# Where the turn of a unit's outputs stands among the maxima, in the first attention of a two-layer kernel

## The chip, the cores and the metric

The kernel runs on one core of one Trainium2 chip. The metric is the device time in microseconds (us) of one execution. The engines are TensorE (PE in the profile, its weight loads PEld), VectorE (DVE), ScalarE (ACT), GpSimd (POOL) and the DMA queue of SyncE (SP). Each runs its own instructions in order, and they meet through semaphores.

## The reference

Two layers, each an attention and a mixture of experts with adaptive layer norms, on 1024 tokens of width 256. The change touches the attention of the first layer alone:

```python
h = _layernorm(x, axis=-1) * (1 + ca) + sa
q = (X @ Wq).reshape(B, S, 32, 8).transpose(0, 2, 1, 3)     # 32 query heads of width 8
k = (X @ Wk).reshape(B, S, 8, 8).transpose(0, 2, 1, 3)      # 8 key heads, 4 query heads share one
v = (X @ Wv).reshape(B, S, 8, 8).transpose(0, 2, 1, 3)
...
weights = jax.nn.softmax(scores, axis=-1)
out = jnp.einsum('bhqk,bhkd->bhqd', weights, v)
return out @ Wo
```

## The kernel before

The function `attention0_heads` works through 16 **units** (`UNITS`). A unit is one group of 4 query heads that share a key head, with one half (512) of the queries. Each unit has 8 **steps** (`STEPS`, numbered `kt` 0 to 7), one for each 128 keys. So there are 128 steps, and three engines share them.

- **TensorE** computes the scores of a step, keys in the partitions and queries in the free dimension, in two pairs of heads (`scores`, L714). It multiplies the probabilities of the step but one before with the values (`values`, L728), into one PSUM bank that collects a unit. And it works ahead: the row maxima that the softmax of a later unit subtracts need the scores the other way round, queries in the partitions. These are products of a **block** each, 128 queries by 512 keys of one head (`max_blocks`, L703), 32 blocks for a unit (`BLOCKS`), four for each step, taken a unit and ten blocks ahead.
- **VectorE** reduces each of these block products to its maxima (`find_max`, L894). With the last block of a unit it makes the negated maxima of the unit in two parts (`split_max`, L903 to L911), which TensorE folds into the queries of that unit (`spread_q_max`, L684 and L687, at step 6 of the unit before).
- **ScalarE** takes the exponentials of the scores (L869), and copies out of PSUM: the spread queries (L799), the repeated keys (L821), and at the end of step 1 the collected outputs of the unit before (`values_out`, L805).

The block products go through a **ring** of two places in PSUM: place 0 is a pair of banks (4 and 5), place 1 is bank 6 (`MAX_BANKS`, `MAX_SIZE`). Entries alternate between the two places. So an entry in place 0 holds two blocks (a **double** here) and one in place 1 holds one (a **single**). TensorE may fill a place once VectorE has read the entry two before (`m_bank` waits on `max_free`). Four blocks a step in entries of 2 and 1 give steps of three kinds, by a table that `m_until` makes once: double, single, double; single, double, single; and single, double.

TensorE writes a step in this order: at `kt` 3 the product that spreads the queries of two units on (`spread_q`, L676), at `kt` 6 `spread_q_max`, at `kt` 1 of units 2, 4, 6 and 8 the repeated keys of a later group (`keys`, L669); then the first maxima entry, the first pair of scores, the second entry, the second pair of scores, the value products, and the third entry where the step has one.

Each unit's outputs have to be **turned**, tokens into the partitions: four transposes (`turn`, L737) into one place of the ring, from the copy `ac_ot` that ScalarE made. VectorE takes the reciprocal of the sums and multiplies (`outputs`, L919 and L921). The turn takes a place of the ring like a maxima entry, in the order of both engines, and so moves the kinds of the entries behind it by one. Here it stands at the head of step 4, ahead of everything in it (`TURN_STEP = 4`), for the unit before; in the last unit, which has no maxima left, at the head of step 3 (`TURN_LAST`). The turn of the last unit follows its last value products.

Behind the last unit's turn of the unit before, TensorE turns the first half of the tokens (`ao.turn`), multiplies by the output weights (`ao.product`), and turns in the first part of the following norm (`NormPart`, `token_banks`).

Of the kernel before, what the change touches and what calls it, by code (L numbers as in the profile page):

```python
# [25 lines left out]
GQ = HEADS // KV_HEADS  # L26
# [469 lines left out]
def attention0_heads(nc, chip, att, norm, T_BANKS, M_BANKS):  # L496
# [4 lines left out]
    UNITS, STEPS = KV_HEADS * NH, NJ  # L501
    LEAD = 10
# [3 lines left out]
    SCALE = float(DH) ** -0.5  # L506
    BLOCKS, BLOCKS_Q = GQ * NJ, GQ * NH
    SCORE_BANKS, MAX_BANKS, MAX_SIZE, PVB = (0, 2), (4, 6), (2, 1), 7
    QA_STEP, QB_STEP, TURN_STEP = 3, 6, 4
    TURN_LAST, OUT_TURN, OUT_PRODUCTS = 3, 4, 6  # L510
    ao = att.output
    with ExitStack() as ctx:
        qT, krep, vall, repq_r, id_r, out, kk = att.qT, att.krep, att.vall, att.repq_r, att.id_r, att.output.out, att.kk
# [17 lines left out]
        def group_of(u):  # L531
            return u // NH, u % NH
# [49 lines left out]

        m_place = {}

        def m_until(blocks):

            taken = []
            done = m_until.blocks
            while done < min(blocks, UNITS * BLOCKS):
                n = len(m_place)  # L590
                size = min(MAX_SIZE[n % 2], BLOCKS - done % BLOCKS)
                m_place[done] = n, size
                taken.append(done)
                done += size
            m_until.blocks = done
            return taken

        m_until.blocks = 0
        lead_blocks = m_until(BLOCKS + LEAD)
        step_blocks = {}  # L600
        for u in range(UNITS):
            for kt in range(STEPS):
                if kt == TURN_STEP and u:
                    m_place["turn", u - 1] = len(m_place), 1
                step_blocks[u, kt] = m_until(BLOCKS + LEAD + GQ * (u * STEPS + kt + 1))
        m_place["turn", UNITS - 1] = len(m_place), 1

        def turn_step(u):
            return TURN_LAST if u == UNITS - 1 else TURN_STEP

        def maxima_of(u):

# [7 lines left out]
        def _(pe):  # L620
# [138 lines left out]
            spread_q_max(0)  # L759
            for u in range(UNITS):  # L760
                for kt in range(STEPS):
                    if kt == turn_step(u) and u:
                        turn(u - 1)
                    if kt == REP_STEP and ("rep", u // NH + 3) in s_place and u % NH == 0 and u // NH + 3 >= KREPS:
                        keys(u // NH + 3)
                    if kt == QA_STEP and u + 2 < UNITS:
                        spread_q(u + 2)
                    if kt == QB_STEP and u + 1 < UNITS:
                        spread_q_max(u + 1)
                    blocks = step_blocks[u, kt]  # L770
                    tile = 1
                    for x in blocks[0:1]:
                        max_blocks(x)
                        tile = (x + m_place[x][1] - 1) % 2
                    scores(u, kt, 0, 1 - tile)
                    for x in blocks[1:2]:
                        max_blocks(x)
                        tile = (x + m_place[x][1] - 1) % 2
                    scores(u, kt, 1, 1 - tile)
                    if u == UNITS - 1 and kt == OUT_TURN:  # L780
                        pe.wait_ge(max_free, m_place["turn", u - 1][0] + 1)
                        ao.turn(pe, 0, T_BANKS)
                    if u == UNITS - 1 and kt >= OUT_PRODUCTS:
                        ao.product(pe, 0, kt - OUT_PRODUCTS, M_BANKS)
                    values(u * STEPS + kt - LAG)
                    for x in blocks[2:]:
                        max_blocks(x)
            ao.done(pe, 0)
            norm.turn_in(pe)
# [85 lines left out]
        @block.vector  # L875
        def _(dve):
            order = Order(dve, order_sem)

            def join(k):

                t, half = JOBS[k]
                dve.wait_ge(score_free, s_place["job", k][0] + 1)
                nc.vector.scalar_tensor_tensor(qT[:, t, half * HALF:(half + 1) * HALF],
                                               hi[:, k % 2, :].bitcast(F32), lane[:, 0:1],
                                               ps[:, SCORE_BANKS[s_place["job", k][1]], :],
                                               ALU.mult, ALU.add).then_inc(job_done, 1)

            def find_max(x):
                u, p = divmod(x, BLOCKS)
                n, size = m_place[x]  # L890
                bank = MAX_BANKS[n % 2]
                flat = part[:, u % 2]
                dve.wait_ge(max_full, n + 1)
                nc.vector.tensor_reduce(flat[:, p:p + size], ps[:, bank:bank + size, :], AX.X, ALU.max)\  # L894
                    .then_inc(max_free, 1)
                if p + size == BLOCKS:
                    split_max(u, n + 1)

            def split_max(u, found):

                dve.wait_ge(max_free, found)
                halves = part[:, u % 2].rearrange("p (x n t) -> p x t n", n=NH, t=2)
                order.link(nc.vector.tensor_reduce(nm[:, u % 2].rearrange("p j (h t) -> p (j h) t", t=2), halves, AX.X,  # L903
                                                   ALU.max, negate=True))
                if u >= 2:
                    dve.wait_ge(score_full, s_place["qb", u - 2][0] + 1)
                by_pair = m4q[:, u % 2].rearrange("p q (t h) r -> p q h t r", t=2)
                negated = nm[:, u % 2].rearrange("p j (h t) -> p j h t", t=2)
                hi = by_pair[:, :, :, :, M_HI]
                order.link(nc.vector.tensor_copy(hi, negated))  # L910
                nc.vector.tensor_tensor(by_pair[:, :, :, :, M_LO], negated, hi.bitcast(F32), ALU.subtract)\  # L911
                    .then_inc(m_ready, 1)

            def outputs(u):
                g, qh = group_of(u)
                n, _ = m_place["turn", u]
                dve.wait_ge(max_full, n + 1)
                turned = ps[:, MAX_BANKS[n % 2], :].rearrange("p (q h r) -> p q h r", q=4, h=GQ)
                order.link(nc.vector.reciprocal(rinv[:, u % 2], turned[:, :, :, DH]))  # L919
                cols = out[:, qh * 4:(qh + 1) * 4, g * (GQ * DH):(g + 1) * (GQ * DH)]  # L920
                nc.vector.tensor_tensor(cols.rearrange("p q (h d) -> p q h d", h=GQ), turned[:, :, :, 0:DH],  # L921
                                        rinv[:, u % 2].unsqueeze(3).to_broadcast([P, 4, GQ, DH]), ALU.mult)\
                    .then_inc(max_free, 1)

            nc.vector.memset(m4[:].bitcast(mybir.dt.uint32), 0).then_inc(zeroed, 1)
            dve.wait_ge(zeroed, 1)
            for k in range(2 * NH):
                join(k)
            for i, x in enumerate(lead_blocks):
                find_max(x)  # L930
                if i in AT_JOB:
                    join(AT_JOB[i])
            for u in range(UNITS):
                for kt in range(STEPS):
                    if kt == turn_step(u) and u:
                        outputs(u - 1)
                    for x in step_blocks[u, kt]:
                        find_max(x)
            ao.keep_hi(dve, nc.vector.tensor_copy, 0, T_BANKS)
            ao.keep_lo(dve, 0, T_BANKS)  # L940
            ao.residual(dve, 0, M_BANKS)
            norm.stats(dve)
            outputs(UNITS - 1)
# [1359 lines left out]
def two_adaln_layers_kernel(nc: bass.Bass, x, c0, wmod0, wq0, wk0, wv0, wo0, router0, router_bias0, experts0,  # L2303
                            c1, wmod1, wq1, bq1, wk1, bk1, wv1, bv1, wo1, bo1, router1, router_bias1, experts1,
                            ident, rep_q, rep_k, lanes, tri, out):
    with ExitStack() as ctx:
        chip = Chip(nc, ctx)

        with ExitStack() as stage:
# [3 lines left out]
            with ExitStack() as inner:  # L2313
                att = Attention0(nc, chip, inner, wq0, wk0, wv0, output, rep_q, rep_k, lanes)
                with ExitStack() as start:
                    mod = Modulation(nc, chip, start, 0, c0, wmod0)
                    first_load(nc, chip, x, ident, (mod, att), att)
                    pair = PairTiles(chip, start)
                    parts = [NormPart(nc, chip, NormTiles(chip, start, half, pair=pair), 0, 0, 1, half,
                                      (2 * half, 2 * half + 1), (6, 7) if half else (4, 5), inverts=2 * half)  # L2320
                             for half in range(NH)]
                    first_norm(nc, chip, parts, att, mod)
                parts = [NormPart(nc, chip, tiles[0], 0, 3, 4, 0, (5, 6), (7, 4)),
                         NormPart(nc, chip, tiles[1], 0, 3, 4, 1, (1, 3), (1, 3))]
                attention0_heads(nc, chip, att, parts[0], (4, 5), (6, 4))

# [91 lines left out]
```

## Time and profile before

| what | us |
|---|---|
| median of 3 runs | 1128.55 |
| the runs, lowest and highest | 1123.95, 1129.16 |
| the profiled execution, its own time | 1129.26 |
| span of the profiled execution | 1127.5 |
| first attention, its 16 units in the trace | about 75 to 457 |

| engine | busy us in the whole span | busy, 218 to 434 us |
|---|---|---|
| TensorE matmul | 1056.5 (94%) | 198.8 of 216 |
| VectorE | 796.8 (71%) | 181.4 of 216 |
| ScalarE | 606.1 (54%) | 161.3 of 216 |

The first table has the times as measured from outside, the span is what the profiler saw from the first to the last instruction; 1.8 us lie around it. The second table shows that the stretch of the attention has other shares than the whole. A busy share of TensorE counts matmuls whose ends are modelled and which overlap with what follows.

### The profile page before, as it was taken

What the parts mean: (1) busy time and instruction counts of PE and PEld (TensorE: products, weight loads), DVE (VectorE), ACT (ScalarE), POOL (GpSimd) and SP (SyncE); (2) the same over time, 40 slices, a digit from 0 to 9 for tenths busy, and PEclk for the clock granted to TensorE, in tenths of its full rate; (3) what the DMA queues carried; (4) which work ended last, traced back from release to release, by engine and by line L of the source; (5) the groups of instructions that cost most, each with busy time, mean ns of one, the idle gap of its engine ahead of it and who ended that gap; (6) DMA issues with size and microseconds to landing.
All of it is one profiled execution on the core that took longest, in us unless ns stands there. A gap on an engine that the chain in (4) does not pass through costs nothing. (4 is left out here: it accounts for less than half of the span.)

```text
span 1127.5 us, 15447 instructions
## 1 busy us (share of the span) xinstructions
PE 1056.5 (94%) x5504; PEld 701.7 (62%) x5504; DVE 796.8 (71%) x1230; ACT 606.1 (54%) x831; POOL 214.9 (19%) x166
## 2 busy tenths in 40 slices
PE   7889999999999899899999799999999989999997
PEld 6443333333333333587887588888888767788886
DVE  6587888888888882546666775474746766777766
ACT  2336777777777777332222354353534345666664
POOL 4300101101011000233545000000000603544430
PEclk8888999999999999889999999999999999999999
DMA  4000000000000000313233100000000103544442
GB/s 142 1 1 1 1 1 1 1 1 1 1 1 1 1 1 1 113 68 134 101 106 96 42 1 20 1 19 0 0 0 1 56 19 94 160 144 144 140 123 63
DMA packets 27656, 50.73 MB, mean 45 GB/s; under 512 B 7216, under 2 KB 14128, under 8 KB 27600
## 3 DMA queue, kind: packets, MB, share of 16 engines
q1 hardware_dynamic: 27600, 49.99, 14.1%
q8 instruction: 34, 0.56, 0.2%
q14 instruction: 22, 0.18, 0.0%
HBM read 48.61 MB, written 1.38 MB: 44 GB/s over the span
## 5 line engine op out<-in xcount | busy, mean ns | idle before, releaser
L894 DVE TENSOR_REDUCE ac_mxp<-ps 128x2 f32<-128x1024 f32 (+1 forms) x337 | 312.5, 964 | 56.9 <-PE ps L703 55.4
L869 ACT ACTIVATE ac_p<-ps 128x1024 f32<-128x1024 f32 x256 | 249.2, 1022 | 75.5 <-PE ps L714 71.3
L703 PE MATMUL ps<-a_kk,ac_qa 64*128 64x512 f32 x512 | 158.8, 482 | 33.4 <-DVE ac_mxp L894 29.9
L703 PEld LDWEIGHTS ps<-a_kk,ac_qa 64*128 64x128 f32 x512 | 66.8, 187 | 177.6 <-DVE ac_mxp L894 138.6
L728 PE MATMUL ps<-ac_p,a_vall 128*32 128x512 f32 x1024 | 137.8, 611 | 0.1
L714 PE MATMUL ps<-ac_qb,a_kk 64*128 64x512 f32 x512 | 134.0, 428 | 1.9 <-ACT ac_p L869 1.3
L1460 DVE TENSOR_TENSOR e_hl<-e_hf,e_hh 128x512 fp32r<-128x512 f32 x96 | 102.7, 1107 | 44.2 <-ACT e_hh L1618 43.5
L1720 DVE TENSOR_TENSOR e_hf<-e_t,e_cwb 128x512 f32<-128x512 f32 x96 | 86.3, 926 | 9.3 <-POOL e_hl L1460 8.9
L955 POOL CAST a_kk<-a_krep 32x1024 fp32r<-32x1024 f32 x32 | 33.2, 1037 | 306.0 <-ACT ac_p L869 286.3
L714 PEld LDWEIGHTS ps<-ac_qb,a_kk 64*128 64x128 f32 x512 | 64.6, 189 | 18.5 <-ACT ac_p L869 11.1
L1602 ACT ACTIVATE a_out<-ps 128x512 f32<-128x512 f32 x68 | 40.7, 599 | 61.1 <-PE ps L407 59.9
L1602 ACT ACTIVATE e_a<-ps 128x512 f32<-128x512 f32 x34 | 20.3, 598 | 95.9 <-PE ps L407 95.9
L1618 ACT ACTIVATE e_hh<-e_hf 128x512 fp32r<-128x512 f32 x96 | 55.6, 621 | 23.6 <-DVE e_hf L1720 23.0
L1348 POOL MEMSET e_zero<- 128x1 f32 x2 | 0.2, 98 | 335.5 <-PE ps L407 239.5
L2105 ACT ACTIVATE b_pth<-ps 128x1024 fp32r<-128x1024 f32 x32 | 32.9, 1028 | 50.1 <-PE ps L1997 50.1
L1502 PE MATMUL ps<-e_hh,b_qkh 128*128 128x512 f32 x136 | 54.5, 401 | 2.6 <-ACT e_hh L1618 2.6
L1707 DVE TENSOR_TENSOR e_t<-e_a,ps 128x512 f32<-128x512 f32 x34 | 23.4, 688 | 46.7 <-PE ps L407 32.5
L407 PE MATMUL ps<-h_hi,e_wh 128*128 128x512 f32 x136 | 54.1, 398 | 0.7 <-PEq L1034 0.5
L1502 PE MATMUL ps<-e_hh,b_qkl 128*128 128x512 f32 x136 | 54.4, 400 | 0.0
L1336 POOL TENSOR_TENSOR b_qkl<-e_raw,b_qkh 128x512 fp32r<-128x512 f32 x34 | 53.6, 1577 | 2.7
L407 PE MATMUL ps<-h_hi,b_qkh 128*128 128x512 f32 x136 | 53.8, 395 | 0.3 <-PEq L1878 0.3
L407 PE MATMUL ps<-h_lo,e_wh 128*128 128x512 f32 x136 | 53.7, 395 | 0.0
(259 smaller groups left out, 2144.7 us busy)
## 6 DMA issues: line engine op xcount, KB each, us to landing
e_cwb<-e_cwd SPq DMA_DIRECT2D x64, 256.0 KB, 3.8
e_raw<-in_experts SPq DMA_DIRECT2D x34, 256.0 KB, 2.5
e_cwb<-e_cwd SPq DMA_DIRECT2D x16, 512.0 KB
e_raw<-in_experts SPq DMA_DIRECT2D x17, 384.0 KB, 2.9
mo_w<-in_wmod SPq DMA_DIRECT2D x2, 1536.0 KB, 7.7
x_tok<-in_x SPq DMA_DIRECT2D x2, 512.0 KB, 4.2
out_x<-a_out SPq DMA_DIRECT2D x4, 256.0 KB, 2.3
a_out<-in_rep_k SPq DMA_DIRECT2D x1, 512.0 KB, 8.7
```

The source lines that it names most:

```text
L407: last = nc.tensor.matmul(pe_out, w(k), m(k), start=(opens and i == 0), stop=(closes and i == n - 1))
L703: last = nc.tensor.matmul(ps[:, bank + i, :], qa[rows, u % 2, j * P:(j + 1) * P], kk[g % 2][rows, h, half * HALF:(half + 1) * HALF], start ...
L714: last = nc.tensor.matmul(ps[:, bank + tile, :], kk[group_of(u)[0] % 2][rows, head_of(pair, tile), kt * P:(kt + 1) * P], qb[rows, u % 2, : ...
L728: last = nc.tensor.matmul(ps[h * QUAD:(h + 1) * QUAD, PVB, :], vall[:, group_of(u)[0], kt, :], probs[:, step % SLOTS, h, :], start=(kt == ...
L869: nc.scalar.activation(probs[:, step % SLOTS, pair::2, :], ps[:, bank:bank + 2, :], ACT.Exp, scale=SCALE).then_inc(score_free, 1)
L894: nc.vector.tensor_reduce(flat[:, p:p + size], ps[:, bank:bank + size, :], AX.X, ALU.max)\
L1336: nc.gpsimd.tensor_tensor(w_lo[:], raw[:], w_hi[:].bitcast(F32), ALU.subtract).then_inc(self.w_split, 1)
L1460: op(hl[:, ring, :], source, hh[:, ring, :].bitcast(F32), ALU.subtract).then_inc(hl_done, 1)
L1502: return nc.tensor.matmul(chip.ps[:, c * NH + half, :], w[slot][:, WUP + c * P:WUP + (c + 1) * P], h[:, ring, :], start=opens, stop=closes ...
L1602: nc.scalar.activation(a[:, parity, :], chip.ps[:, bank, :], ACT.Silu if gated else ACT.Relu)\
L1618: nc.scalar.activation(hh[:, ring, :], source, ACT.Copy).then_inc(hh_done, 1)
L1720: nc.vector.tensor_tensor(hf[:, ring, :], t[:, t_slot, half, :], cwb[:, cw_slot, half, :], ALU.mult)\
```

## The change

`TURN_STEP` becomes 3. The turn of the unit before no longer stands at the head of a step but behind the value products of step 3, ahead of that step's third maxima entry. To give the ring the same order, the table of entries is now made in two parts for each step: up to two entries first (`early_blocks`), then the place of the turn, then what is left (`late_blocks`). VectorE follows the same order. In the last unit the turn stands in step 3 between the scores and the value products. Since the turn takes its place earlier, the kinds of all entries behind it change, and the turns of units 0, 14 and 15 stand in the other place of the ring, which also moves one bank of the norm that follows.

```diff
-    QA_STEP, QB_STEP, TURN_STEP = 3, 6, 4
-    TURN_LAST, OUT_TURN, OUT_PRODUCTS = 3, 4, 6
+    QA_STEP, QB_STEP, TURN_STEP = 3, 6, 3
+    OUT_TURN, OUT_PRODUCTS = 4, 6
...
-        def m_until(blocks):
+        def m_until(blocks, most=BLOCKS * 2):
...
-            while done < min(blocks, UNITS * BLOCKS):
+            while done < min(blocks, UNITS * BLOCKS) and len(taken) < most:
...
-        step_blocks = {}
+        early_blocks, late_blocks = {}, {}
         for u in range(UNITS):
             for kt in range(STEPS):
+                target = BLOCKS + LEAD + GQ * (u * STEPS + kt + 1)
+                early_blocks[u, kt] = m_until(target, 2)
                 if kt == TURN_STEP and u:
                     m_place["turn", u - 1] = len(m_place), 1
-                step_blocks[u, kt] = m_until(BLOCKS + LEAD + GQ * (u * STEPS + kt + 1))
+                late_blocks[u, kt] = m_until(target)
...
@@ tensor
-                    if kt == turn_step(u) and u:
-                        turn(u - 1)
...
                     scores(u, kt, 1, 1 - tile)
+                    if u == UNITS - 1 and kt == TURN_STEP:
+                        turn(u - 1)
...
                     values(u * STEPS + kt - LAG)
-                    for x in blocks[2:]:
+                    if 0 < u < UNITS - 1 and kt == TURN_STEP:
+                        turn(u - 1)
+                    for x in late_blocks[u, kt]:
                         max_blocks(x)
...
@@ vector
-                    if kt == turn_step(u) and u:
+                    for x in early_blocks[u, kt]:
+                        find_max(x)
+                    if kt == TURN_STEP and u:
                         outputs(u - 1)
-                    for x in step_blocks[u, kt]:
+                    for x in late_blocks[u, kt]:
                         find_max(x)
...
-                parts = [NormPart(nc, chip, tiles[0], 0, 3, 4, 0, (5, 6), (7, 4)),
+                parts = [NormPart(nc, chip, tiles[0], 0, 3, 4, 0, (5, 4), (7, 4)),
```

What `m_until` gives for the steps of a unit, from unit 2 to unit 13 (1 a single, 2 a double, the bar is where the value products stand, T the turn):

```
step      0      1      2      3       4        5      6      7
before    21|2   12|    12|1   21|2    T 21|    21|2   12|    12|1
now       12|    12|1   21|2   12|T    21|2     12|    12|1   21|2
```

Line numbers of `attention0_heads` move by one: on TensorE L703 is L702 after the change, L737 is L736; on VectorE L894 is L895, L919 is L920.

**The turn on TensorE.** TensorE, steps 3 and 4 of a unit from 2 on: L703 is a block of maxima (a double is x2), L714 the scores, L728 the value products, L737 the turn. Before:

```order
L728 MATMUL ps<-ac_p,a_vall 32x512 x4
L703 MATMUL ps<-a_kk,ac_qa 128x512 x2
L737 MATMUL ps<-ident,ac_ot 128x128 x4
L703 MATMUL ps<-a_kk,ac_qa 128x512 x2
L714 MATMUL ps<-ac_qb,a_kk 128x512 x2
```

and now:

```order
L702 MATMUL ps<-a_kk,ac_qa 128x512 x2
L713 MATMUL ps<-ac_qb,a_kk 128x512 x2
L727 MATMUL ps<-ac_p,a_vall 32x512 x4
L736 MATMUL ps<-ident,ac_ot 128x128 x4
L702 MATMUL ps<-a_kk,ac_qa 128x512 x2
L713 MATMUL ps<-ac_qb,a_kk 128x512 x2
```

The double that stood between the value products and the turn is gone; the step has no third entry, so the turn is the first thing behind the value products and the double behind it is the first entry of step 4.

**The folded maxima on TensorE.** TensorE, end of step 5 and head of step 6: L684 and L687 fold the maxima of the next unit into its queries. Before:

```order
L728 MATMUL ps<-ac_p,a_vall 32x512 x4
L703 MATMUL ps<-a_kk,ac_qa 128x512 x2
L684 MATMUL ps<-a_qT,a_repq_r 128x512
L687 MATMUL ps<-a_id_r,ac_m 128x128 x4
L703 MATMUL ps<-a_kk,ac_qa 128x512
```

and now:

```order
L727 MATMUL ps<-ac_p,a_vall 32x512 x4
L683 MATMUL ps<-a_qT,a_repq_r 128x512
L686 MATMUL ps<-a_id_r,ac_m 128x128 x4
L702 MATMUL ps<-a_kk,ac_qa 128x512
```

Step 5 has lost its third entry, the double ahead of L684. In the same way step 0 has lost the double ahead of the repeated keys of step 1 (L669, now L668), in the four units that have them.

**The turn and the split on VectorE.** VectorE, steps 3 to 5 of a unit: L894 reduces an entry, L919 and L921 are the outputs, L903 to L911 the split. Before:

```order
L894 TENSOR_REDUCE ac_mxp<-ps 128x1
L894 TENSOR_REDUCE ac_mxp<-ps 128x2
L919 RECIPROCAL ac_ri<-ps 128x16
L921 TENSOR_TENSOR a_out<-ps,ac_ri 128x4x32
L894 TENSOR_REDUCE ac_mxp<-ps 128x2
L894 TENSOR_REDUCE ac_mxp<-ps 128x1
L894 TENSOR_REDUCE ac_mxp<-ps 128x2
L903 TENSOR_REDUCE ac_nm<-ac_mxp 128x16
```

and now:

```order
L895 TENSOR_REDUCE ac_mxp<-ps 128x2
L920 RECIPROCAL ac_ri<-ps 128x16
L922 TENSOR_TENSOR a_out<-ps,ac_ri 128x4x32
L895 TENSOR_REDUCE ac_mxp<-ps 128x2
L895 TENSOR_REDUCE ac_mxp<-ps 128x1
L895 TENSOR_REDUCE ac_mxp<-ps 128x2
L895 TENSOR_REDUCE ac_mxp<-ps 128x1
L904 TENSOR_REDUCE ac_nm<-ac_mxp 128x16
```

VectorE has the same 32 blocks in a unit. From the outputs to the split it now reduces four entries where it reduced three.

## Rows read from the trace of the kernel before

**Rows 1.** The page: span, and busy time by engine.

```profile
span 1127.5 us, 15447 instructions
PE 1056.5 (94%) x5504; PEld 701.7 (62%) x5504; DVE 796.8 (71%) x1230; ACT 606.1 (54%) x831; POOL 214.9 (19%) x166
```

**Rows 2.** Windows: stretch, its length, busy PE, PEld, DVE, ACT, POOL, then clock.

```profile
233.16:256.68 23.52, 21.59 (x141) 8.65 (x139) 20.46 (x26) 17.44 (x20) 0.00 (x0) 1.00 0.00 1
256.68:280.50 23.82, 22.67 (x143) 8.99 (x141) 20.47 (x26) 18.17 (x21) 4.15 (x4) 1.00 0.00 1
114.67:421.62 306.95, 284.32 (x1804) 113.45 (x1802) 265.95 (x338) 229.07 (x251) 24.89 (x24) 1.00 0.00 1
```

**Rows 3.** Who waited for whom, 218 to 421 us: total, times, longest.

```profile
PEld ps L703 <- DVE ac_mxp L894: 73.4, 88, 1.3
DVE ac_mxp L894 <- PE ps L703: 24.9, 69, 0.7
```

**Rows 4.** Timeline of VectorE: start, length, instruction, idle time before it.

```profile
248.15 3.05 DVE L894 TENSOR_REDUCE ac_mxp<-ps 128x2 f32<-128x1024 f32 x3 [0.53 <-PE ps L703]
251.62 1.82 DVE L894 TENSOR_REDUCE ac_mxp<-ps 128x1 f32<-128x512 f32 x2 [0.43 <-PE ps L703]
253.74 0.69 DVE L894 TENSOR_REDUCE ac_mxp<-ps 128x1 f32<-128x512 f32 x1 [0.29 <-PE ps L703]
...
256.79 1.22 DVE L894 TENSOR_REDUCE ac_mxp<-ps 128x2 f32<-128x1024 f32 x1 [0.36 <-PE ps L703]
257.93 0.25 DVE L919 RECIPROCAL ac_ri<-ps 128x16 f32<-128x16 f32 x1
...
260.75 1.23 DVE L894 TENSOR_REDUCE ac_mxp<-ps 128x2 f32<-128x1024 f32 x1 [0.32 <-PE ps L703]
262.01 0.19 DVE L903 TENSOR_REDUCE ac_nm<-ac_mxp 128x16 f32<-128x32 f32 x1
...
262.55 3.64 DVE L894 TENSOR_REDUCE ac_mxp<-ps 128x1 f32<-128x512 f32 x4
```

**Rows 5.** Timeline of TensorE, the same unit.

```profile
249.43 0.50 PE L703 MATMUL ps<-a_kk,ac_qa 64*128 64x512 f32 x2 [0.85 <-DVE ac_mxp L894]
...
250.10 1.07 PE L728 MATMUL ps<-ac_p,a_vall 128*32 128x512 f32 x8
251.09 0.49 PE L703 MATMUL ps<-a_kk,ac_qa 64*128 64x512 f32 x1
...
256.68 0.66 PE L737 MATMUL ps<-ident,ac_ot 128*128 128x128 f32 x4
258.06 0.50 PE L703 MATMUL ps<-a_kk,ac_qa 64*128 64x512 f32 x2 [0.73 <-DVE ac_mxp L894]
...
258.63 0.41 PE L703 MATMUL ps<-a_kk,ac_qa 64*128 64x512 f32 x1
...
259.21 1.06 PE L728 MATMUL ps<-ac_p,a_vall 128*32 128x512 f32 x8
...
262.79 0.47 PE L684 MATMUL ps<-a_qT,a_repq_r 128*128 128x512 f32 x1
...
263.58 0.50 PE L703 MATMUL ps<-a_kk,ac_qa 64*128 64x512 f32 x1
```

**Rows 6.** Timeline of TensorE, repeated keys and the value products behind them.

```profile
271.56 0.73 PE L669 MATMUL ps<-a_qT,ap_rk_r 128*128 128x512 f32 x2
...
273.93 1.07 PE L728 MATMUL ps<-ac_p,a_vall 128*32 128x512 f32 x8
```

**Rows 7.** Timeline of both engines, last unit, where the turn follows value products.

```profile
438.89 0.65 PE L737 MATMUL ps<-ident,ac_ot 128*128 128x128 f32 x4
...
439.47 0.73 PE L714 MATMUL ps<-ac_qb,a_kk 64*128 64x512 f32 x4
439.58 0.26 DVE L919 RECIPROCAL ac_ri<-ps 128x16 f32<-128x16 f32 x1 [12.00 <-PE ps L737]
```

**Rows 8.** Timeline of TensorE in unit 0, value products at the lower clock.

```profile
89.32 1.83 PE L728 MATMUL ps<-ac_p,a_vall 128*32 128x512 f32 x8
```

More of the change, by code:

```diff
@@ L599, in attention0_heads @@
         lead_blocks = m_until(BLOCKS + LEAD)
-        step_blocks = {}
+        early_blocks, late_blocks = {}, {}
         for u in range(UNITS):
             for kt in range(STEPS):
+                target = BLOCKS + LEAD + GQ * (u * STEPS + kt + 1)
+                early_blocks[u, kt] = m_until(target, 2)
                 if kt == TURN_STEP and u:
                     m_place["turn", u - 1] = len(m_place), 1
-                step_blocks[u, kt] = m_until(BLOCKS + LEAD + GQ * (u * STEPS + kt + 1))
+                late_blocks[u, kt] = m_until(target)
         m_place["turn", UNITS - 1] = len(m_place), 1
-        def turn_step(u):
-            return TURN_LAST if u == UNITS - 1 else TURN_STEP
         def maxima_of(u):
@@ L769, in _ @@
                         spread_q_max(u + 1)
-                    blocks = step_blocks[u, kt]
+                    blocks = early_blocks[u, kt]
                     tile = 1
```

## The prediction

> **What bounds the kernel now.** The page says that TensorE is busy 94% of the span and VectorE 71% [rows 1]. That is a mean over stages, so I went to the windows of the stage that is changed. From one turn of outputs to the next lies one unit: 23.52 us, of which VectorE works 20.46 [rows 2]. The unit after it has the repeated keys in it and takes 23.82. The thirteen units between the first and the last turn that have maxima beside them take 306.95.
>
> Who waits for whom is the second view: TensorE's loads for maxima wait for VectorE, and VectorE waits for TensorE's maxima, 24.9 us in 69 pieces [rows 3]. Both at once means a ring that is too short: VectorE idles 3.06 us a unit (23.52 less 20.46), although TensorE also stands and waits for it. The loop of the two sets the unit; ScalarE, 17.44 of 23.52, only follows. The reader should see in the timeline of VectorE where its idle time lies [rows 4]: always behind a group of value products, which TensorE must write before the next entry. After single and double the idle time is 0.43, before a third entry that is a single 0.29, before a third entry that is a double 0.53 or less. What VectorE has queued when the value products start decides how much of them shows. So the question is what the new order queues there.
>
> **The durations.** From the start of a maxima product to the start of its reduction: 0.53 to 0.55 (251.09 to 251.62). A single holds VectorE for 0.60 and frees its place after 0.69, a double 1.14 and 1.22; together 1.82 [rows 4]. A freed place lets TensorE start 0.06 later (the double of 248.15 is read at 249.37, TensorE goes at 249.43). From such a double to the value products 0.67, from such a single about the same, from the value products to the next product 0.99 (250.10 to 251.09) [rows 5]. The fold of maxima, L684 and L687, holds TensorE 0.79 [rows 5]. The split holds VectorE 0.54, or 0.58 from the end of the reduction before it, the outputs 0.57 [rows 4].
>
> **The turn.** Before, a double is written ahead of it, so the four transposes and the way to VectorE are hidden: the reciprocal starts at 257.93, right when that double is read [rows 4]. TensorE then waits 0.73 for the place of the next double [rows 5]. Now the turn comes straight behind value products. There is one such place in the trace, in the last unit: 0.70 from turn to reciprocal, 0.59 from turn to the next product [rows 7]. With value products 0.67 after the freed double and the turn 0.99 later, VectorE gets it 0.06 + 0.67 + 0.99 + 0.70 = 2.42 after that double starts to be free. It has a single and a double to do from there, 1.82: about 0.6 idle. The wait of 0.73 on TensorE goes, but VectorE, which that wait did not idle, gets nothing for it.
>
> **The whole unit, written out.** I put TensorE's turn at 0 and follow both engines with these durations. For the order of before this gives 23.51, against 23.52 measured, so the durations suffice. For the new order:
> - Outputs from 0.70 to 1.27. Step 4: double reduced from 1.18, single 2.32 to 3.01, value products at 1.98 (0.58 behind the single, 258.63 to 259.21 [rows 5]), third entry at 2.97, reduced from 3.52. Idle 0.51 where before it was 0.32.
> - Step 5: single 4.66, split to 5.93, double 5.93 to 7.15. The place was free at 4.74, so TensorE wrote the double at 4.80 and the value products at 5.47. At 6.46 it comes to the fold, which before had a double ahead of it that kept VectorE busy (four entries in a row, 3.64, no idle time [rows 4]). Now nothing is ahead: next single at 7.26, reduced from 7.80. Idle 0.65 where before it was none.
> - Step 6: third entry 0.29 late. Step 7: third entry 0.51 late, reduced from 12.85. Steps 0 and 1: double from 14.68, value products at 14.80, next single at 16.33, idle 0.43, then 0.29. Step 2: third entry 0.52 late. Step 3: double from 23.22, value products at 23.34, turn at 24.33, VectorE idle about 0.6.
>
> The new unit is 24.33, so 0.81 longer, and 13 of them give 10.5 us. Two bounds stay: if neither the fold nor the turn were to idle VectorE, these two would give back 0.65 + 0.59 = 1.24 a unit, 16 us. The row nearest to that is the run of four without idle time, but it has the third double in it which the new order lacks; the rows that are like the new one, an entry straight behind value products, all show idle time of 0.43 or more. I take the written out value.
>
> **The repeated keys.** In units 2, 4, 6 and 8 they stand at step 1. Before, a double was queued ahead of them, and they cost 23.82 less 23.52, 0.30 [rows 2]. From their start to the value products behind them it is 2.37, since ScalarE must copy them first [rows 6]. Now they stand behind the value products of step 0, at 15.79, and the next value products come at 18.16 and not at 16.91: 1.25. The low bound is the old 0.30. VectorE has 1.82 of work where 2.2 is already not covered, so I take 1.25; four times 0.95 more is 3.8 us.
>
> **First and last.** The first turn comes 0.43 earlier, as its third entry is behind it, but stands in the pair of banks, so the double of step 4 must wait for the outputs (about 0.6): 0.2 lost. In unit 15 the turn stands behind both score groups of step 3, ScalarE gets its scores some 0.5 sooner, and the value products come as much later: 0 to -0.5, taken at 0. The change of a bank in the norm touches nothing that waits. ScalarE and POOL execute the same instructions as before, VectorE the same blocks in one entry more (338 entries for 337, some 0.05 us); no DMA moves.
>
> **The sum.** 10.5 + 3.8 + 0.2 = 14.5 us on 1129.26 of the profiled execution. That execution is 0.7 above the median 1128.55, so in terms of the median it is 1143.1, say 1143.
>
> **Rivals.**
> - The saved wait counts. TensorE is 92% busy here and waits 0.73 at each turn [rows 5]; if TensorE set the pace, 14 turns would give 14 x 0.73 = 10.2 us: 1118. For it: its share and the removed wait. Against it: VectorE had work all that time. It decides the other way if VectorE has over 2.42 us of work queued when the double of step 3 is freed; it has 1.82. This is the rival on the faster side.
> - No change. VectorE's work, 20.46 a unit, is untouched, and what one gap gains another loses: 1129. For it: in the row before the split VectorE goes without idle time over 3.6 us, so it has some slack there. Against it: each gap lies behind value products, and the new order makes three of them larger and none much smaller.
> - The keys stay hidden, 0.30 each: 1139.
> The Trainium skill, "Perfetto Trace Analysis", section "Identifying the Most-Contended Engine", says that the busy share of matmuls is a poor measure, and that the engine with the highest occupancy should be worked on; by the load share (8.65 of 23.52) and VectorE's 20.46 of 23.52 that engine is VectorE, and since its work stays, that rule alone would give the second rival. The Trainium skill, "TensorE: Matmul & The Clock Gate", section "A second HAM failure mode: psum-queue depth-cycling", tells of a kernel whose short idle times between groups, as it cycles through PSUM banks, made the clock swing between its levels; by it the last rival would come.
>
> **How the numbers follow.** The forecast 0.70; keys hidden 0.10; a lower clock 0.08; no change 0.07; faster 0.05. The predicted time is 1143. The range goes down past the hidden keys (1139) to where half of the idle time at the fold is hidden as well (another 4.2): 1135. It goes up to the clock rival, 1146, and 2 more for sizes taken from single rows: 1148. Slower by over 0.5% (5.6 us, about what a measurement can tell) 0.88, within 0.07, faster 0.05.
>
> **What would show it.** From turn to turn 24.3 us, 25.6 in the four units with keys, and VectorE idle 3.8 to 4 in it. Before the reciprocal of L920 an idle time of about 0.6, by TensorE's turn. Before the first single behind L686 about 0.65. TensorE's wait of 0.73 behind the turn gone. VectorE's busy time in the attention the same. I am wrong if the reciprocal starts without idle time, if the unit is at 23.5 or less, or if the keys' units are only 0.3 longer than the others.

## The result, and the profile after

| | before | after |
|---|---|---|
| median, us | 1128.86 (4 runs) | 1145.91 (4 runs) |
| lowest and highest | 1123.95, 1131.48 | 1144.27, 1148.40 |
| profiled execution, its span | 1129.26, 1127.5 | 1148.40, 1146.6 |

The ratio is 1.0157, with a 95% interval of 1.0134 to 1.0181: 17 us slower. In the page of the changed kernel no engine is busy more than 5.1 us longer, so most of the loss is idle time. Its head, where TensorE's share has fallen by one point and VectorE's too (compare [rows 1]):

```profile
span 1146.6 us, 15442 instructions
PE 1061.6 (93%) x5504; PEld 702.9 (61%) x5504; DVE 797.1 (70%) x1231; ACT 607.9 (53%) x831; POOL 214.9 (19%) x166
```

The windows of the changed kernel, from turn to turn: a unit with the repeated keys, one without, and the thirteen from the first turn to the fourteenth (the columns are those of [rows 2]):

```profile
267.41:293.07 25.66, 22.77 (x144) 8.73 (x141) 20.37 (x27) 18.54 (x21) 4.13 (x4) 1.00 0.00 1
293.07:317.49 24.42, 21.89 (x143) 8.49 (x139) 20.39 (x27) 17.49 (x20) 0.00 (x0) 1.00 0.00 1
...
116.53:439.58 323.05, 287.64 (x1806) 111.19 (x1802) 265.50 (x340) 231.38 (x251) 24.83 (x24) 1.00 0.00 1
```

24.42 for 23.52, 25.66 for 23.82, and 323.05 for 306.95, with VectorE busy 265.5 where it was busy 265.95. So 16.1 us are lost in these thirteen units, and all of it is idle time of VectorE, at a granted clock of 1.00 throughout. The spans differ by 19.1. The value products ahead of the first turn, up to which both kernels have the same order, came 2.3 later (115.53 for 113.24). That is a difference of executions and not of kernels: the changed kernel with its keys elsewhere (`a_keys0` below) reaches the first turn at 114.89, 1.6 sooner, with the same order up to there. The turn itself follows them after 1.00 and no longer after 1.43, so it is 1.9 later (116.53 for 114.67). Then come 16.1 in the thirteen units, 0.9 in the last two, 0.2 in all that follows.

Who waits for whom, 218 to 435 us: VectorE's waits for maxima are 31.9 us in 217 us of time, for 24.9 in 203 before [rows 3], and TensorE's waits for VectorE are no longer than before:

```profile
PEld ps L702 <- DVE ac_mxp L895: 71.1, 79, 1.3
...
DVE ac_mxp L895 <- PE ps L702: 31.9, 62, 1.1
```

Where the idle time lies stands in the timeline of VectorE, one ordinary turn with its fold and the keys behind it, and the head of the next turn (answers to [rows 4]):

```profile
268.11 0.26 DVE L920 RECIPROCAL ac_ri<-ps 128x16 f32<-128x16 f32 x1 [0.58 <-PE ps L736]
268.40 0.29 DVE L922 TENSOR_TENSOR a_out<-ps,ac_ri 128x128 f32<-128x128 f32 x1
268.61 1.81 DVE L895 TENSOR_REDUCE ac_mxp<-ps 128x2 f32<-128x1024 f32 x2
270.94 1.82 DVE L895 TENSOR_REDUCE ac_mxp<-ps 128x2 f32<-128x1024 f32 x2 [0.53 <-PE ps L702]
272.80 0.19 DVE L904 TENSOR_REDUCE ac_nm<-ac_mxp 128x16 f32<-128x32 f32 x1
...
273.35 1.22 DVE L895 TENSOR_REDUCE ac_mxp<-ps 128x2 f32<-128x1024 f32 x1
275.23 1.82 DVE L895 TENSOR_REDUCE ac_mxp<-ps 128x1 f32<-128x512 f32 x2 [0.67 <-PE ps L702]
277.42 2.42 DVE L895 TENSOR_REDUCE ac_mxp<-ps 128x1 f32<-128x512 f32 x3 [0.36 <-PE ps L702]
280.35 3.05 DVE L895 TENSOR_REDUCE ac_mxp<-ps 128x2 f32<-128x1024 f32 x3 [0.52 <-PE ps L702]
284.49 1.82 DVE L895 TENSOR_REDUCE ac_mxp<-ps 128x1 f32<-128x512 f32 x2 [1.08 <-PE ps L702]
287.19 2.42 DVE L895 TENSOR_REDUCE ac_mxp<-ps 128x1 f32<-128x512 f32 x3 [0.88 <-PE ps L702]
290.13 3.04 DVE L895 TENSOR_REDUCE ac_mxp<-ps 128x2 f32<-128x1024 f32 x3 [0.53 <-PE ps L702]
```

Three rows carry the loss. The reciprocal, which started without idle time, comes 0.58 late. The first reduction behind the split and the double, 275.23, comes 0.67 late: TensorE's fold stands bare behind value products. And 284.49 and 287.19, 1.08 and 0.88, are the keys; without them these two rows have 0.42 and 0.29. A little comes back behind the turn: from the outputs to the next reduction it is 0.21 here (268.40 to 268.61), where it was 0.40 (258.21 to 258.61 in the kernel before). On TensorE the same places read, with the wait of 0.73 behind the turn [rows 5] gone:

```profile
266.42 1.06 PE L727 MATMUL ps<-ac_p,a_vall 128*32 128x512 f32 x8
267.41 0.65 PE L736 MATMUL ps<-ident,ac_ot 128*128 128x128 f32 x4
268.00 0.50 PE L702 MATMUL ps<-a_kk,ac_qa 64*128 64x512 f32 x2
...
272.88 1.07 PE L727 MATMUL ps<-ac_p,a_vall 128*32 128x512 f32 x8
273.88 0.49 PE L683 MATMUL ps<-a_qT,a_repq_r 128*128 128x512 f32 x1
...
274.70 0.50 PE L702 MATMUL ps<-a_kk,ac_qa 64*128 64x512 f32 x1
...
283.29 0.73 PE L668 MATMUL ps<-a_qT,ap_rk_r 128*128 128x512 f32 x2
...
285.66 1.06 PE L727 MATMUL ps<-ac_p,a_vall 128*32 128x512 f32 x8
```

From the turn at 267.41 to the double at 268.00 is 0.59, without a wait; from the keys to their value products 2.37, as before [rows 6].

### The profile page after: what moved, and what is told of

Read it like the earlier page. It is cut to its first block and busy times, and to the rows that moved or that the text cites. A ratio compares the mean times of both kernels' runs of the same rounds, so it can differ in the third digit from the quotient of the medians.

```text
span 1146.6 us, 15442 instructions
## 1 busy us (share of the span) xinstructions
PE 1061.6 (93%) x5504; PEld 702.9 (61%) x5504; DVE 797.1 (70%) x1231; ACT 607.9 (53%) x831; POOL 214.9 (19%) x166
## 3 DMA queue, kind: packets, MB, share of 16 engines
q1 hardware_dynamic: 27600, 49.99, 14.5%
## 5 line engine op out<-in xcount | busy, mean ns | idle before, releaser
L895 DVE TENSOR_REDUCE ac_mxp<-ps 128x2 f32<-128x1024 f32 (+1 forms) x338 | 311.3, 960 | 61.9 <-PE ps L702 61.8
L870 ACT ACTIVATE ac_p<-ps 128x1024 f32<-128x1024 f32 x256 | 252.3, 1023 | 82.5 <-PE ps L713 79.0
L702 PE MATMUL ps<-a_kk,ac_qa 64*128 64x512 f32 x512 | 154.7, 483 | 43.9 <-DVE ac_mxp L895 41.6
L702 PEld LDWEIGHTS ps<-a_kk,ac_qa 64*128 64x128 f32 x512 | 64.9, 187 | 172.7 <-DVE ac_mxp L895 130.0
L713 PE MATMUL ps<-ac_qb,a_kk 64*128 64x512 f32 x512 | 142.3, 429 | 2.6 <-ACT a_krep L822 1.3
L1621 ACT ACTIVATE e_hh<-e_hf 128x512 fp32r<-128x512 f32 x96 | 55.6, 621 | 23.6 <-DVE e_hf L1723 21.6
L407 PE MATMUL ps<-h_hi,e_wl 128*128 128x512 f32 x136 | 53.7, 395 | 0.0
```

Of the source, the lines that this page charges most:

```text
L407: last = nc.tensor.matmul(pe_out, w(k), m(k), start=(opens and i == 0), stop=(closes and i == n - 1))
L702: last = nc.tensor.matmul(ps[:, bank + i, :], qa[rows, u % 2, j * P:(j + 1) * P], kk[g % 2][rows, h, half * HALF:(half + 1) * HALF], start ...
L713: last = nc.tensor.matmul(ps[:, bank + tile, :], kk[group_of(u)[0] % 2][rows, head_of(pair, tile), kt * P:(kt + 1) * P], qb[rows, u % 2, : ...
L870: nc.scalar.activation(probs[:, step % SLOTS, pair::2, :], ps[:, bank:bank + 2, :], ACT.Exp, scale=SCALE).then_inc(score_free, 1)
L1621: nc.scalar.activation(hh[:, ring, :], source, ACT.Copy).then_inc(hh_done, 1)
```

## The experiments

Every experiment is read in two ways: the ratio of its runs to runs of the kernel before on the same chip, and the unit from turn to turn in its trace, which shows tenths of a microsecond that the whole time does not.

**Is the turn covered before, and bare after?** The four transposes are issued twice, into the same place, in the kernel before and in the changed one:

```diff
-                for q in range(4):
+                for q in list(range(4)) * 2:
                     last = nc.tensor.transpose(ps[:, bank, q * P:(q + 1) * P], ...)
```

> The kernel before, with every turn's four transposes issued twice into the same place (16 turns, some 0.5 us of TensorE each; nothing else changes). Theory (VectorE and the ring set the unit, and the turn of before is covered): the reciprocal still starts when the double ahead of it is read, the unit stays at 23.5 us, and only the last two turns, which nothing covers, cost about 1 us: 1129 to 1131. Rival (TensorE sets the pace): 16 x 0.5 = 8 us, 1137.

> The changed kernel, with every turn's four transposes issued twice. Theory (the turn behind the value products is bare): VectorE waits for it, so the idle time before the reciprocal grows from 0.6 to 1.1 us, the unit from 24.43 to about 24.9, and 16 turns cost 8 us over the changed kernel, 1154. Rival (the turn costs nothing where it stands now, and the loss is in the kinds of the entries alone): 1146 to 1148.

The kernel before with twice the transposes: 1.0026 (1.0010 to 1.0041). Its thirteen units take 307.04 us for 306.95, so nothing of thirteen turns shows. The last turn, which nothing covers, makes its interval 18.56 for 18.13, 0.43 longer. The median of 1131.56 lies a little above the expected 1129 to 1131; what is left of the 1 to 5 us of its interval is not to be found in the trace, whose execution took 1128.82. In its timeline VectorE still goes from the double to the reciprocal without idle time:

```profile
257.02 1.23 DVE L894 TENSOR_REDUCE ac_mxp<-ps 128x2 f32<-128x1024 f32 x1 [0.37 <-PE ps L703]
258.16 0.25 DVE L919 RECIPROCAL ac_ri<-ps 128x16 f32<-128x16 f32 x1
```

The changed kernel with twice the transposes: 1152.94 us, 1.0214 (1.0186 to 1.0241). The unit is 24.86 for 24.43, and the idle time before the reciprocal 1.03 for 0.58:

```profile
269.38 0.26 DVE L920 RECIPROCAL ac_ri<-ps 128x16 f32<-128x16 f32 x1 [1.03 <-PE ps L736]
```

So four more transposes are free at the old place and cost 0.43 at the new one, all of their time. TensorE's own work does not set the unit; what VectorE has to do meanwhile decides.

**The place of the turn, or the kinds of the entries?** The change does both. In the first of the next two the kernel before gets its turn at the head of step 3, which gives the later steps the kinds of the changed kernel while a double still stands ahead of the turn:

```diff
-    QA_STEP, QB_STEP, TURN_STEP = 3, 6, 4
+    QA_STEP, QB_STEP, TURN_STEP = 3, 6, 3
...
-                parts = [NormPart(nc, chip, tiles[0], 0, 3, 4, 0, (5, 6), (7, 4)),
+                parts = [NormPart(nc, chip, tiles[0], 0, 3, 4, 0, (5, 4), (7, 4)),
```

> The kernel before with its turn at the head of step 3 (not step 4), so the entries of the steps have the kinds of the changed kernel but for step 3 (double, single), while the turn still has a double ahead of it. It parts the two sides of the change: the kinds of the entries, and the place of the turn. Theory: the fold of step 6 and the keys of step 1 are bare, the turn is covered; units of 23.9 to 24.0, the keys' units 0.9 more: 8 to 10 us over before, 1138. Rival (all the loss is the bare turn): 1129. Rival (all the loss is the kinds): 1146.

1141.62 us, 1.0113 (1.0086 to 1.0140). The unit is 24.04, one with keys 25.27. The expectation had the places right and the sizes too small: 24.04 for 23.9 to 24.0, the keys 1.23 and not 0.9 above it, and the time 3.6 above the 1138. Both rivals that put all of the loss on one side fall. The fold and the keys cost here what they cost in the changed kernel, and the turn is covered:

```profile
263.23 0.25 DVE L919 RECIPROCAL ac_ri<-ps 128x16 f32<-128x16 f32 x1
...
272.46 1.83 DVE L894 TENSOR_REDUCE ac_mxp<-ps 128x1 f32<-128x512 f32 x2 [0.68 <-PE ps L703]
...
281.72 1.82 DVE L894 TENSOR_REDUCE ac_mxp<-ps 128x1 f32<-128x512 f32 x2 [1.09 <-PE ps L703]
```

The second goes to the other side: the changed kernel with the turn behind the value products of step 2. There the turn gets a third entry behind it, a double. Steps 5 to 1 keep the kinds of before, so the fold and the keys keep their double ahead of them. Steps 2 to 4 do not, against the expectation, which has step 4 among those that keep them: the third entry of step 2 is now a double, step 3 is single and double, step 4 single, double, single. So it is the place without the kinds only where the fold and the keys are concerned:

```diff
-    QA_STEP, QB_STEP, TURN_STEP = 3, 6, 3
+    QA_STEP, QB_STEP, TURN_STEP = 3, 6, 2
...
-                parts = [NormPart(nc, chip, tiles[0], 0, 3, 4, 0, (5, 4), (7, 4)),
+                parts = [NormPart(nc, chip, tiles[0], 0, 3, 4, 0, (5, 6), (7, 4)),
```

> The changed kernel with TURN_STEP 2: the turn stands behind the value products as in the change, but in a step that has a third entry, and the steps 4 to 1 have the kinds of the kernel before (fold and keys behind a double). It is the change's place without its kinds. Theory (some of the loss is the place, most the kinds): reciprocal 0.6 late, fold without idle time, keys 0.2 to 0.3; units of 23.6 to 23.8: 1131 to 1133. Rival (the place is the whole loss): 1141 or more.

1128.07 us, 0.9979 (0.9964 to 0.9994), a little faster than before. The expectation missed: the unit is 23.35, not 23.6 to 23.8. Its timeline:

```profile
276.77 0.26 DVE L920 RECIPROCAL ac_ri<-ps 128x16 f32<-128x16 f32 x1 [0.45 <-PE ps L736]
277.06 0.29 DVE L922 TENSOR_TENSOR a_out<-ps,ac_ri 128x128 f32<-128x128 f32 x1
277.27 3.03 DVE L895 TENSOR_REDUCE ac_mxp<-ps 128x2 f32<-128x1024 f32 x3
280.73 1.82 DVE L895 TENSOR_REDUCE ac_mxp<-ps 128x1 f32<-128x512 f32 x2 [0.42 <-PE ps L702]
282.84 1.82 DVE L895 TENSOR_REDUCE ac_mxp<-ps 128x1 f32<-128x512 f32 x2 [0.29 <-PE ps L702]
```

The reciprocal is late here too, by 0.45. But the outputs hold VectorE while TensorE writes the third entry and the spread of the queries behind it, and three entries run without idle time. Up to the split the idle times that the view marks are 0.45, 0.42 and 0.29, together 1.16. Before, they were 0.29, 0.18, 0.36 and 0.32 ([rows 4] and the first row below), 1.15. So the bare turn trades idle time of its own for idle time behind it, and comes out even.

What makes the unit shorter stands right behind the outputs. In the kernel before, the double behind the turn can be written only when the double ahead of it has been read (TensorE's wait of 0.73 [rows 5]), and VectorE, done with the outputs, gets it late. The view marks no idle time there, but from L921 to the next reduction it is 0.40, and here, from L922 to the next reduction, 0.21 (277.06 to 277.27). The rows of the kernel before:

```profile
254.61 1.82 DVE L894 TENSOR_REDUCE ac_mxp<-ps 128x2 f32<-128x1024 f32 x2 [0.18 <-PE ps L703]
...
258.21 0.29 DVE L921 TENSOR_TENSOR a_out<-ps,ac_ri 128x128 f32<-128x128 f32 x1
258.61 1.82 DVE L894 TENSOR_REDUCE ac_mxp<-ps 128x2 f32<-128x1024 f32 x2
```

These 0.19 are about the 0.16 by which the unit is shorter. The changed kernel gets them too (268.40 to 268.61), but has no third entry behind the turn to trade with.

**How much of the place is the value products?** The changed kernel with the turn ahead of the value products of step 3 in all units, where it has it in the last:

```diff
-                    if u == UNITS - 1 and kt == TURN_STEP:
+                    if u and kt == TURN_STEP:
                         turn(u - 1)
...
-                    if 0 < u < UNITS - 1 and kt == TURN_STEP:
-                        turn(u - 1)
```

> The changed kernel with the turn ahead of the value products of step 3 and not behind them, in all units (as the changed kernel has it in the last). The kinds of the entries stay. Theory: the turn is now covered by the double of step 3, but then the value products are bare in front of the next double, so VectorE idles there about 0.46 and not 0.6 before the outputs; the next single is written 0.25 sooner. Unit 24.43 less 0.2 to 0.3, so 3 to 4 us less than the changed kernel: 1143. Rival (the value products ahead of the turn are the whole loss of the turn's place): 24.05 as with the turn at the head of step 3, 5 us less: 1141.

1142.26 us, 1.0113 (1.0093 to 1.0133), unit 24.13: 0.30 of the 0.39 by which the changed kernel is above the turn at the head of step 3. The rival's time of 1141 is within reach of the runs, its unit of 24.05 is not. The reciprocal is on time again, and the idle time stands one row later:

```profile
264.34 0.25 DVE L918 RECIPROCAL ac_ri<-ps 128x16 f32<-128x16 f32 x1
264.63 0.29 DVE L920 TENSOR_TENSOR a_out<-ps,ac_ri 128x128 f32<-128x128 f32 x1
265.44 1.82 DVE L893 TENSOR_REDUCE ac_mxp<-ps 128x2 f32<-128x1024 f32 x2 [0.52 <-PE ps L702]
```

**The repeated keys.** The changed kernel with the keys at step 0, behind the third entry of step 7:

```diff
-    REP_STEP = 1
+    REP_STEP = 0
```

> The changed kernel with the repeated keys of units 2, 4, 6 and 8 at step 0 and not at step 1, so that they stand behind a double (the third entry of step 7) and not behind value products. Theory (what was queued ahead of them covered them before): the four units cost 0.2 to 0.4 us more than the others and no longer 1.23, so 3.5 to 4 us less than the changed kernel, 1142. Rival (they cost 1.2 wherever they stand, by ScalarE's copy): 1146, no change.

1142.34 us, 1.0108 (1.0077 to 1.0139). The four units with keys take 24.72 where the others take 24.42: 0.30 again, as in the kernel before, for 1.23 in the changed one. The cost of the keys is the cover ahead of them, not ScalarE's copy.

**The fold.** The changed kernel with the fold at step 7, behind a third entry that is a single:

```diff
-    QA_STEP, QB_STEP, TURN_STEP = 3, 6, 3
+    QA_STEP, QB_STEP, TURN_STEP = 3, 7, 3
```

> The changed kernel with the fold of the maxima (L683, L686) at step 7 and not at step 6. There a third entry that is a single stands ahead of it, in place of bare value products. It tests what the fold costs where it is bare: the idle time of 0.67 behind it at step 6 should go to none, as the split then covers the value products. Theory: but at step 7 a single of 0.69 does not cover value products and 0.8 of fold either, so some 0.6 of idle time comes up before step 7's double; unit within 0.1 of 24.43, 1145 to 1147. Rival (the fold is free behind any third entry): 24.43 less 0.6, 8 us less, 1138.

1143.61 us, 1.0138 (1.0115 to 1.0162), unit 24.29. The 0.67 at step 6 goes and 0.58 comes up at step 7:

```profile
271.45 3.04 DVE L895 TENSOR_REDUCE ac_mxp<-ps 128x2 f32<-128x1024 f32 x3
274.91 0.69 DVE L895 TENSOR_REDUCE ac_mxp<-ps 128x1 f32<-128x512 f32 x1 [0.42 <-PE ps L702]
276.17 1.82 DVE L895 TENSOR_REDUCE ac_mxp<-ps 128x2 f32<-128x1024 f32 x2 [0.58 <-PE ps L702]
```

The rival (free behind any third entry) falls. The theory had the idle time right and the unit slightly off, 0.14 and not under 0.1 below the changed kernel, and the time 1.4 under its range. A single of 0.69 is no cover for a fold of 0.8; the double of 1.22 that stood there before was.

**Can either kernel be beaten?** If idle time hangs on what stands ahead of a product, the kernel before has one such place left: the spread of the queries at step 3, behind a single, with 0.18 of idle time behind it. Behind the turn of step 4 TensorE waits anyway. The second of the two adds two blocks of lead:

```diff
-    QA_STEP, QB_STEP, TURN_STEP = 3, 6, 4
+    QA_STEP, QB_STEP, TURN_STEP = 4, 6, 4
...
-    LEAD = 10
+    LEAD = 12
```

> The kernel before with the product that spreads the queries two units on at step 4 (behind the turn) and not at step 3. At step 3 it stands behind a third entry that is a single, VectorE idles 0.18 behind it; behind the turn TensorE waits 0.73 for VectorE anyway. Theory: the 0.18 goes, 0.04 of it comes back before the next entry; unit 23.52 less 0.14, 2 us in all: 1127. Rival (nothing, the idle time moves to the next entry): 1129.

> The same with the maxima 12 blocks ahead and not 10 (LEAD). It keeps the kinds of the steps but moves the split to the end of step 5's second entry and ends the maxima half a step sooner. Theory: another 0.1 to 0.15 a unit, 1.5 us, 1125 to 1126. Rival: the maxima are never late by the unit, so two blocks more of lead change nothing: 1127.

With the spread moved: 1127.31 us, 0.9984 (0.9973 to 0.9995), unit 23.41, 0.10 shorter where 0.14 was expected. Of the 0.18 nearly all comes back ahead of the third entry of step 3, which is now 0.52 late for 0.36:

```profile
254.74 1.22 DVE L894 TENSOR_REDUCE ac_mxp<-ps 128x2 f32<-128x1024 f32 x1 [0.52 <-PE ps L703]
```

What is left is that three entries run in a row there, 2.42 in the trace, where they were apart before, 0.69 and 1.82: an interrupted row costs VectorE 0.09 beside the idle time that is marked.

With the lead as well: 1125.34 us, 0.9964 (0.9946 to 0.9983), unit 23.13, the shortest of all, 0.28 and not 0.15 below the other. The row that the lead changes is the one around the split, which now stands behind the single of step 4 and lets five entries run without idle time, where step 5 had idle time of 0.32 ahead of it [rows 4]. The expectation had the split at step 5 and so did not count on this row:

```profile
259.95 1.82 DVE L894 TENSOR_REDUCE ac_mxp<-ps 128x2 f32<-128x1024 f32 x2
261.81 0.19 DVE L903 TENSOR_REDUCE ac_nm<-ac_mxp 128x16 f32<-128x32 f32 x1
...
262.35 4.92 DVE L894 TENSOR_REDUCE ac_mxp<-ps 128x2 f32<-128x1024 f32 x5
```

The same idea on the changed kernel with the turn in step 2:

```diff
-    LEAD = 10
+    LEAD = 13
```

> The changed kernel with the turn behind the value products of step 2, ahead of its third entry (TURN_STEP 2), and maxima 13 blocks ahead (LEAD), which keeps the kinds that this gave with 10 and moves the split. Theory: unit at 23.3 as with a lead of 10, the end of the maxima one step sooner, 1 us: 1127. Rival (the moved split idles VectorE as in the changed kernel): 23.6 or more, 1131.

1130.72 us, 1.0020 (1.0006 to 1.0033), unit 23.57 for 23.35 with a lead of 10. This expectation missed. The split has moved a step ahead, behind the double of step 4. It still hides the value products there, where the third entry was only 0.29 late anyway, but no longer those of step 5, whose third entry now comes 0.52 late:

```profile
265.12 0.19 DVE L904 TENSOR_REDUCE ac_nm<-ac_mxp 128x16 f32<-128x32 f32 x1
...
265.67 2.41 DVE L895 TENSOR_REDUCE ac_mxp<-ps 128x1 f32<-128x512 f32 x3
268.60 3.08 DVE L895 TENSOR_REDUCE ac_mxp<-ps 128x2 f32<-128x1024 f32 x3 [0.52 <-PE ps L702]
```

The split covers TensorE as a maxima entry does, and is worth most where the cover is shortest. Whether another lead would suit this order was not tried.

## Why the prediction was right, point by point

| kernel | unit, us | unit with keys | first to fourteenth turn |
|---|---|---|---|
| before | 23.51 | 23.82 | 306.95 |
| turn at the head of step 3 | 24.04 | 25.27 | 317.76 |
| turn ahead of the value products of step 3 | 24.13 | 25.39 | 319.51 |
| the change | 24.43 | 25.66 | 323.05 |
| the change, keys at step 0 | 24.42 | 24.72 | 319.24 |
| the change, fold at step 7 | 24.29 | 25.56 | 321.38 |
| turn behind the value products of step 2 | 23.35 | 23.64 | 304.85 |

**What bounds the unit.** Right: VectorE's work is the same to 0.5 us in thirteen units, and the loss is its idle time. The doubled transposes show that TensorE's share of 92% was no bound: four more in every turn cost nothing where they were covered.

**The turn.** Predicted 0.6 of idle time before the reciprocal and 0.59 to the next product; measured 0.58 and 0.59. TensorE's wait of 0.73 went. The prediction says that VectorE gets nothing for it. It gets the 0.19 behind the outputs; the written out unit has this in it, since it lets the double be reduced from 1.18, before the outputs end at 1.27.

**The fold.** Predicted 0.65, measured 0.67. What the sum missed is the step behind it. I wrote the value products of step 6 as if ScalarE had no part in them, but the second score product waits for the bank from which it copies the folded queries, so the third entry of that step is 0.36 late and not 0.29. That is 0.07 of the 0.10 by which the unit, 24.43 for 24.33, was predicted too short, 1.3 us in thirteen units; the rest is 0.01 or 0.02 in several places. VectorE's idle time, 24.42 less 20.39, is 4.03, just above the 3.8 to 4 that were named as a sign. The term of 10.5 measured 12 (13 times 0.92).

**The keys.** Predicted 1.25 for 0.30; measured 1.23 for 0.31, so 3.7 for 3.8 us. The changed order of step 0 was the cause, as the run with the keys at step 0 shows.

**First and last.** The 0.2 was right in size, and half of its reasoning was not. The first turn does come 0.43 earlier: 1.00 behind its value products (115.53 to 116.53), where it was 1.43 (113.24 to 114.67). And the interval behind it is 0.6 longer than the others with keys (26.25 for 25.65), which leaves 0.17. But this is not a wait for the outputs. TensorE waits 0.25 for them there, and VectorE goes from the outputs to three entries without idle time. It has one more single to reduce in this interval, the third entry of step 3, which only here stands behind the turn: the reductions take 20.18 us where they take 19.43 in the interval of the third turn. That the two came out alike is luck.

The last two units were taken at 0. In the profiled execution they took 0.9 more, with a stretch of low clock in them that the kernel before did not have there: the windows give 0.66 for 447 to 452 us, after VectorE had finished the maxima, and value products took 1.67:

```profile
447.00:452.00 5.00, 4.74 (x26) 1.11 (x24) 0.00 (x0) 3.85 (x5) 0.00 (x0) 0.66 0.00 0
```

The run with the keys at step 0 has the same order there and no such stretch, and its last two units take 35.28 for 35.40 before. So the order costs nothing there, and what is more in the changed kernel's execution goes with the low clock.

**The sum.** 14.5 was predicted and 17 measured between medians, and the interval of the ratio reaches from 15 to 20 us. By the terms of the prediction the trace has 15.7: 16.1 from the first to the fourteenth turn, less the 0.43 by which the first turn is earlier. The 1.2 above the prediction comes from the term of 10.5, which measured 12. The rest, up to the 17, is placed by no term; the interval leaves room for it. The time lies inside the range.

**The rivals.** The saved wait (1118) and no change (1129) are out. Hidden keys are out. The lower clock came for a short stretch in one execution, behind the maxima, where TensorE had waited 0.98 for VectorE's split and 0.26 for ScalarE's copy. The run with the keys at step 0 has the same two waits, 0.99 and 0.26, at a granted clock of 1.00, so what made it fall stays open. In the 323 us with the ring the granted clock is 1.00, with VectorE's 62 waits in the stretch from 218 us on. The Trainium skill, "TensorE: Matmul & The Clock Gate", section "A second HAM failure mode: psum-queue depth-cycling", tells of a swinging clock with such a stream; in the ring of this kernel the trace shows none, a granted clock of 1.00 over 323 us.

**How the loss divides.** With the turn at the head of step 3 and covered, the kinds of the entries cost 0.53 a unit (24.04 less 23.51); from there to the change it is another 0.39, of which the value products ahead of the turn are 0.30. Thirteen times 0.92, four times 0.92 for the keys, and 0.6 for the first interval make 16.2, for the 16.1 that were lost from the first turn to the fourteenth. The keys are a matter of kinds too, so two thirds of the change's loss (6.9 + 3.7 us) come from the new order of the ring and one third (5.1) from what now stands ahead of the turn. This holds for one order of counting: the kinds of step 3 differ between the two kernels as well, and with a third entry behind it a turn behind value products cost nothing.

## What to carry to other kernels

Where two engines pass work through a ring of two places, neither is busy all the time, and a product that is no part of the ring costs the engine behind the ring whatever it has not got queued at that moment. So price each such product by what stands right ahead of it, and when an entry is put into a ring whose places differ in size, write out which entries stand ahead of every other product afterwards: here the moved turn was worth less than the doubles that it took from ahead of the fold and the keys. A wait that disappears from the busiest engine is worth only what of it the other one had stood idle for: here 0.19 of 0.73.

## What the runs showed that I had not expected

- A turn behind bare value products can gain: with a third entry behind it the unit fell to 23.35 from 23.51, although the reciprocal came 0.45 late. The idle time that the view marks was the same; the 0.19 behind the outputs was not marked.
- Reductions in a row take less than apart: three entries 2.42, one and two 0.69 and 1.82.
- Work of VectorE between the entries is cover. Moving the split by two blocks of lead gave 0.28 a unit in one order (23.41 to 23.13), and moving it by three cost 0.22 in another (23.35 to 23.57).
- Four transposes of 128 by 128 in float32, added to four, take TensorE 0.43 (24.43 to 24.86), 0.11 each, though each is shown as 0.27 long: they overlap.
